# Cross-attention on one core: the loop over pairs written out, semantic scores split by TensorE and ScalarE

### Which function is being tuned?

```python
q = x @ Wq;  k_text = text @ Wk;  v_text = text @ Wv;  ip_k = ip @ Wk_ip;  ip_v = ip @ Wv_ip
text_out = softmax(heads(q) @ heads(k_text).T * scale) @ heads(v_text)
scores = heads(q) @ heads(ip_k).T * scale
text_probs = softmax(q @ k_text.T * scale)            # all channels together
q_sem = text_probs @ text
sem = q_sem @ ip.T * scale                             # 256 x 43 for each image
ip_probs = softmax(scores + 0.5 * sem) * spatial_mask
out = (text_out + ip_probs @ heads(ip_v)) @ Wout + bout + x
```

### Which lines change?

- All ten iterations are written out; DMA addresses and semaphore counts are constants.
- The semantic scores are taken relative to the last image token (the same constant off all image scores of a query, which their softmax cancels), so 42 tokens times 3 parts = 126 rows; the 129th row's DMA and buffer go.
- Their split: before, ScalarE rounds, VectorE subtracts from the PSUM bank into float32, ScalarE rounds again, VectorE and GpSimd write the last parts. Now ScalarE rounds, TensorE subtracts the rounded part in the PSUM bank by a matmul with a selection matrix of -1, ScalarE rounds, TensorE subtracts again, ScalarE writes the pack at the iteration's end.
- The text softmax is scaled by four ScalarE copies, not by one VectorE product. The token products (g_out) move from ScalarE to VectorE, which subtracts the last token.

```diff
-            iteration(0, 0, False, False, True, True)
-            iteration(1, 1, False, True, True, True)
-
-            with eng.Fori(0, PAIRS // 2 - 2) as i:
-                iteration(2 * i + 2, 0, True, True, True, True)
-                iteration(2 * i + 3, 1, True, True, True, True)
...
+            for j in range(PAIRS + 2):
+                iteration(j, j % 2, j >= 2, 1 <= j <= PAIRS, j < PAIRS, j + 1 < PAIRS)
...
-                if nxt:
-                    need(sp, s_low, j + 2)
-                    sem_row(q)
...
+            def less_high(j):
+                need(pe, s_hi, j + 2)
+                pe.matmul(PJ[0][0:R_SEM, :], less[0], sem_step[:, :], start=False, stop=True,
+                          skip_group_check=True).then_inc(s_less_hi, 1)
...
                     if old and n == N_PV - 1:
                         value_products(j, q, n - 1)
+                    if nxt and n == SEM_AT:
+                        less_high(j)
                     if cur and n in VALUES_AT:
                         values(j, q, VALUES_AT.index(n), nxt)
+                    if nxt and n == SEM_AT:
+                        less_middle(j)
...
+            def text_norm(j):
+                need(act, l_recip, j + 2)
+                for t in range(TILES):
+                    done = act.activation(l_exp[:, t, :], l_exp[:, t, :], ACT.Copy, scale=l_rec[:, t:t + 1])
+                done.then_inc(l_normed, 1)
...
             def sem_high(j):
                 need(act, sem_mm, j + 2)
-                need(act, s_pack, j + 1)
-                need(act, s_low, j + 1)
-                act.activation(sem_hi[:, :], PJ[0][:, :], ACT.Copy).then_inc(s_hi, 1)
+                act.activation(sem_step[:, :], PJ[0][0:R_SEM, :], ACT.Copy).then_inc(s_hi, 1)
...
+            def sem_out(j, q, old):
+                need(act, s_less_mid, j + 2)
+                if old:
+                    need(act, st_mm, N_ST * j)
+                act.activation(sempack[q ^ 1][:, :], PJ[0][0:R_SEM, :], ACT.Copy).then_inc(s_pack, 1)
...
-                dve.tensor_tensor(l_exp[:, :, :], l_exp[:, :, :],
-                                  l_rec[:, :].unsqueeze(2).broadcast_to((P, TILES, T)), ALU.mult).then_inc(l_normed, 1)
-
-            def sem_parts(j, q, old):
-
-                need(dve, s_hi, j + 2)
-                need(dve, s_pack, j + 1)
-                need(dve, s_low, j + 1)
-                dve.scalar_tensor_tensor(sem_rest[:, :], sem_hi[:, :], coef[:, 0:1], PJ[0][:, :], ALU.mult,
-                                         ALU.add).then_inc(s_rest, 1)
...
+            def g_out(j, u):
+                need(dve, g_mm, j + 2)
+                need(dve, sem_mm, j + 1)
+                dve.tensor_scalar(g_sb[u][:], PJ[1][0:T, N * u:N * u + NR].unsqueeze(1).broadcast_to((T, 3, NR)),
+                                  PJ[1][0:T, N * u + NR:N * (u + 1)], SCALE * SEM_SCALE,
+                                  ALU.subtract, ALU.mult).then_inc(g_done, 1)
```

More of the change, by code:

```diff
@@ L41 @@
 T, N = 77, 43
+NR = N - 1
+R_SEM = 3 * NR
 TOK = T + N
@@ L61 @@
 R_QK = SLOTS * D
-R_SEM = R_QK
-R_MAX = R_QK + 1
+R_MAX = R_QK
 R_ALL = R_MAX + 6
@@ L84 @@
 BIAS_AT = [5, 5, 6, 9]
-START = "K K K Q0 K Q1 K Q2 G K K L K P K S K K K".split()
+START = "K K K Q0 K Q1 K Q2 G K K L K P K S K S1 K S2 K".split()
 LH = P
@@ L94 @@
 C_COEF = C_ID + P
-C_END = C_COEF + 4
+C_END = C_COEF + 2
 B_ID = 0
@@ L99 @@
 B_SELQ = B_SELT + TOK
-B_END = B_SELQ + HG * N
+B_LESS = B_SELQ + HG * N
+B_END = B_LESS + 2 * P
 def xattn_kernel(nc, xT, xr, ctxT, fside, wq, wk, wkip, wv, wout, bout, cf, cb, krows, out):
@@ L124, in xattn_kernel @@
         sel_t = cbs[:, B_SELT:B_SELT + TOK]
-        sel_q = cbs[:, B_SELQ:B_END]
+        sel_q = cbs[:, B_SELQ:B_LESS]
+        less = [cbs[0:R_SEM, B_LESS + P * i:B_LESS + P * i + R_SEM] for i in range(2)]
         weights_exps = sb("weights_exps", [P, 2 * KC * C], F32)
@@ L154, in xattn_kernel @@
         v_sb = [[sb(f"v_sb{i}{u}", [TOK, 2, CHUNKS * HG, 32], F32) for u in range(2)] for i in range(2)]
[L155 to L160, removed]
+        sempack = [sb(f"sempack{i}", [R_SEM, Q2], BF16) for i in range(2)]
+        g_sb = [sb(f"g_sb{u}", [T, 3, NR], F32) for u in range(2)]
+        sem_step = sb("sem_step", [R_SEM, Q2], BF16)
         l_max = sb("l_max", [P, TILES], F32)
@@ L193, in xattn_kernel @@
         d_qpack = [sem(f"d_qpack{c}") for c in range(3)]
-        d_mrow, d_semrow, d_out = sem("d_mrow"), sem("d_semrow"), sem("d_out")
+        d_mrow, d_out = sem("d_mrow"), sem("d_out")
         k_mm, k_hi, k_rs, k_mid, k_low = (sem(n) for n in ("k_mm", "k_hi", "k_rs", "k_mid", "k_low"))
@@ L204, in xattn_kernel @@
         pT_mm, pT_done, sem_mm = sem("pT_mm"), sem("pT_done"), sem("sem_mm")
-        s_hi, s_rest, s_mid, s_pack, s_low = (sem(n) for n in ("s_hi", "s_rest", "s_mid", "s_pack", "s_low"))
+        s_hi, s_less_hi, s_mid, s_less_mid, s_pack = (
+            sem(n) for n in ("s_hi", "s_less_hi", "s_mid", "s_less_mid", "s_pack"))
         sq_mm, sq_max, sq_sub, sq_exp = sem("sq_mm"), sem("sq_max"), sem("sq_sub"), sem("sq_exp")
@@ L270, in _ @@
             for i in range(2):
-                sp.dma_start(kpack[i][R_SEM:R_ALL, :, :].bitcast(U16), krows).then_inc(d_const, 16)
+                sp.dma_start(kpack[i][R_MAX:R_ALL, :, :].bitcast(U16), krows).then_inc(d_const, 16)
             sp.dma_start(mask_raw[:], fside.rearrange("(a s) -> a s", a=1).broadcast_to((P, S))).then_inc(d_const, 16)
@@ L290, in pack @@
                                  q_parts[0:D * nh, c, Q_PART[s], :]).then_inc(d_qpack[c], 16)
-            def sem_row(q):
-                sp.dma_start(qpack[q ^ 1][R_SEM:R_SEM + 1, :, :],
-                             sem_low[2 * N - 1:2 * N, :].unsqueeze(1).broadcast_to((1, H, Q2))).then_inc(d_semrow, 16)
             for c in range(3):
@@ L302, in _ @@
             sp.dma_start(ctx_sb[1][:], ctxT[1]).then_inc(d_ctx, 16)
-            sp.wait_ge(s_low, 1)
-            sem_row(1)
             sp.wait_ge(k_low, 3 * GROUPS)
@@ L380, in values @@
                 if i == 0:
-                    need(pe, s_rest, j + 1)
+                    need(pe, s_pack, j + 1)
                 elif i == 1:
@@ L439, in semantic, with less_middle @@
                 for u in range(2):
-                    mm = pe.matmul(PJ[0][:, S * u:S * (u + 1)], g_sb[u][:].rearrange("p r n -> p (r n)")[:, 0:P],
-                                   pT_sb[:, S * u:S * (u + 1)], start=True, stop=True, skip_group_check=True)
+                    mm = pe.matmul(PJ[0][0:R_SEM, S * u:S * (u + 1)], g_sb[u][:].rearrange("p r n -> p (r n)"),
+                                   pT_sb[:, S * u:S * (u + 1)], start=(u == 0), stop=False, skip_group_check=True)
                 mm.then_inc(sem_mm, 1)
+            def less_high(j):
+                need(pe, s_hi, j + 2)
+                pe.matmul(PJ[0][0:R_SEM, :], less[0], sem_step[:, :], start=False, stop=True,
+                          skip_group_check=True).then_inc(s_less_hi, 1)
+            def less_middle(j):
+                need(pe, s_mid, j + 2)
+                pe.matmul(PJ[0][0:R_SEM, :], less[1], sem_step[:, :], start=False, stop=True,
+                          skip_group_check=True).then_inc(s_less_mid, 1)
             def logits(j, q, t, g, b):
@@ L450, in logits @@
                 ip = b[:, :].rearrange("p (h t) -> p h t", t=LH)[:, :, T:TOK]
-                return pe.matmul(ip, sempack[q][:, P * t:P * (t + 1)], sel_q.rearrange("p (h n) -> p h n", h=HG),
+                return pe.matmul(ip, sempack[q][:, P * t:P * (t + 1)], sel_q[0:R_SEM].rearrange("p (h n) -> p h n", h=HG),
                                  start=False, stop=True, skip_group_check=True)
@@ L489, in columns @@
                     need(pe, d_mrow, 16 * j)
-                    need(pe, d_semrow, 16 * j)
                 for i in range(2):
                     need(pe, exped, N_ST * (j - 1) + 2 * n + i - 1)
-                    pe.matmul(ST[i][0:TOK, :].rearrange("p (h q) -> p h q", h=2), sel_t,
-                              sempack[q ^ 1][:, S * u:S * (u + 1)].unsqueeze(1).broadcast_to((P, 2, S)),
+                    pe.matmul(ST[i][0:TOK, :].rearrange("p (h q) -> p h q", h=2), sel_t[0:R_SEM],
+                              sempack[q ^ 1][:, S * u:S * (u + 1)].unsqueeze(1).broadcast_to((R_SEM, 2, S)),
                               start=True, stop=False, skip_group_check=True)
@@ L554, in _ @@
                     semantic(-1)
+                elif item == "S1":
+                    less_high(-1)
+                elif item == "S2":
+                    less_middle(-1)
             pe.wait_ge(d_w, 16 * (1 + KC))
@@ L653, in products_out @@
                 act.activation(hs[:, g // 2, S * u:S * (u + 1)], NU[:, 0:S], ACT.Copy).then_inc(hs_done, 1)
[L655 to L659, removed]
             def text_exp(j):
                 need(act, l_maxed, j + 2)
-                need(act, l_normed, j + 1)
+                need(act, pT_mm, j + 1)
                 for t in range(TILES):
```

(76 more changed lines are left out.)

### Where does the old version spend its time?

The page is one execution under the profiler, slowest core; times in us unless marked ns, Lnnn a source line. Parts: engine busy times, 40 slices in busy tenths (PEclk is TensorE's granted clock), DMA queues, the critical chain, the costliest instruction groups (busy, mean ns, idle before and its releaser), DMA issues. The chain is left out here.

```text
span 534.3 us, 10342 instructions
## 1 busy us (share of the span) xinstructions
PE 457.2 (86%) x3440; PEld 282.7 (53%) x3440; DVE 368.0 (69%) x655; ACT 308.9 (58%) x977; POOL 256.1 (48%) x157
## 2 busy tenths in 40 slices
PE   4989976789989997899859986999899988875976
PEld 3658743544746563466436653556465745542534
DVE  0122379979988898489837987489668965896461
ACT  0333438558954894369715982479547953693350
POOL 6332320036775476347716493447744773375040
PEclk9999988899999999799979998899799978999898
DMA  8797204714273246304650358124731462110021
GB/s 320 237 205 166 93 5 98 153 45 147 64 144 90 101 104 139 103 7 153 123 147 21 124 98 163 59 96 103 128 119 61 125 105 58 57 64 9 1 98 50
DMA packets 48208, 55.91 MB, mean 105 GB/s; under 512 B 20990, under 2 KB 39774, under 8 KB 48142
## 3 DMA queue, kind: packets, MB, share of 16 engines
q1 hardware_dynamic: 48156, 55.23, 40.8%
HBM read 23.61 MB, written 5.24 MB: 54 GB/s over the span
## 5 line engine op out<-in xcount | busy, mean ns | idle before, releaser
L239 POOL TENSOR_TENSOR pt<-pt,mask_sb 120x1024 f32<-120x1024 f32 x70 | 165.1, 2361 | 98.5 <-ACT pt L626 98.5
L626 ACT ACTIVATE pt<-ST 120x512 f32<-120x512 f32 x160 | 89.9, 632 | 41.8 <-PE ST L498 41.6
L374 PE MATMUL PJ<-xT_sb,wq_sb 128*128 128x512 f32 (+1 forms) x144 | 73.3, 649 | 8.1 <-DMA xT_sb<-xT 8.1
L777 DVE TENSOR_TENSOR weights_exps<-SQ,m_neg 128x616 f32<-128x616 f32 (+1 forms) x128 | 78.2, 653 | 2.2
L641 ACT ACTIVATE weights_exps<-LG,m_neg 128x77 f32<-128x77 f32 (+1 forms) x256 | 75.7, 336 | 4.5 <-DVE m_neg L762 4.1
L632 ACT ACTIVATE weights_exps<-weights_exps 128x960 f32<-128x960 f32 x64 | 66.4, 1038 | 18.7 <-DVE weights_exps L777 18.5
L761 DVE TENSOR_REDUCE m_neg<-SQ 128x8 f32<-128x616 f32 x64 | 50.8, 794 | 29.1 <-PE SQ L451 26.5
L493 PE MATMUL ST<-sempack,cbs 128*120 128x512 bf16 x160 | 64.9, 406 | 5.7 <-DMA qpack<-mT_sb 5.7
L931 POOL TENSOR_TENSOR q_parts<-rest,q_parts 128x512 bf16<-128x512 f32 (+1 forms) x24 | 27.8, 1157 | 81.9 <-ACT q_parts L619 81.8
L498 PE MATMUL ST<-qpack,kpack 103*120 103x256 bf16 x320 | 64.1, 282 | 0.0
L514 PE MATMUL NU<-pt,v_sb 120*32 120x256 f32 x640 | 52.0, 397 | 11.9 <-POOL pt L239 8.7
(11 more groups left out here) (71 smaller groups left out, 682.3 us busy)
## 6 DMA issues: line engine op xcount, KB each, us to landing
qpack<-q_parts SPq DMA_DIRECT2D x96, 128.0 KB, 4.5
xT_sb<-xT SPq DMA_DIRECT2D x8, 768.0 KB, 6.6
kpack<-k_parts SPq DMA_DIRECT2D x96, 60.0 KB, 3.7
xr_sb<-xr SPq DMA_DIRECT2D x8, 640.0 KB, 5.2
out<-ctx_hs_ob SPq DMA_DIRECT2D x8, 640.0 KB, 3.2
ctx_hs_ob<-ctxT SPq DMA_DIRECT2D x4, 960.0 KB, 5.4
ctx_sb<-ctxT SPq DMA_DIRECT2D x8, 480.0 KB, 3.7
qpack<-q_parts SPq DMA_DIRECT2D x48, 64.0 KB, 2.5
```

Source lines behind the costliest of these rows:

```text
L239: eng.tensor_tensor(pt[n % 2][:, :, :], pt[n % 2][:, :, :], mask_sb[0:TOK, :].unsqueeze(1).broadcast_to((TOK, HG, S)), ALU.mult).then_inc( ...
L374: mm = pe.matmul(PJ[1][0:nr, :], wq_sb[:, k, P * c:P * c + nr], xT_sb[:, k, :], start=(k == 0), stop=(k == 2))
L626: act.activation(pt[n % 2][:, 2 * i:2 * i + 2, :].rearrange("p h q -> p (h q)"), ST[i][0:TOK, :], ACT.Exp).then_inc(exped, 1)
L777: done = dve.tensor_tensor(row_exps[r % 2][:, :, t0:t1], b[:, :, t0:t1], m_neg[:, kind, at].unsqueeze(2).broadcast_to((P, 2 * HG, t1 - t0) ...
```

### How long did it take before?

| what | number |
| --- | --- |
| time, median of 3 runs (lowest to highest) | 539.32 us (539.26 to 540.55) |
| span of the profiled execution | 534.3 us |
| busy: TensorE, VectorE, ScalarE, GpSimd | 457.2, 368.0, 308.9, 256.1 us |
| iterations 1 to 7, each from one transpose of the maxima to the next | 47.28, 51.56, 58.12, 58.41, 61.76, 54.52, 47.88 us |
| mean granted clock of TensorE in them | 1.00, 1.00, 0.94, 0.94, 0.89, 0.94, 0.96 |
| an ACTIVATE of 128x77 (L641) | 336 ns |

### What happened to the run time?

The kernel now needs 4.0% more time.

| | before | after |
| --- | --- | --- |
| time, median of 4 runs each | 539.93 us | 559.49 us (556.81 to 562.40) |
| ratio | | 1.0403, 95% interval 1.0314 to 1.0491 |
| span of the profiled execution | 534.3 us | 555.7 us |
| busy: TensorE, VectorE, ScalarE, GpSimd | 457.2, 368.0, 308.9, 256.1 us | 466.9, 333.2, 318.2, 245.0 us |
| start and iteration 0, up to the transpose of its maxima | 109.93 us | 114.26 us |

The change made the kernel 4% slower. Iteration 1, which was never part of the loop, lost 8.7 us; iterations 2 to 6 lost 6.3 us although the back edge is gone.

What follows compares the result with a forecast made beforehand. TensorE was taken to bound the middle of the run, busy 48.3 of 51.56 us. Minus 20, plus 10, minus 3, plus 3 was given as about 10 to 14 us saved: 527 us, range 514 to 537.

Steps and rivals of the forecast that it cites:

- writing out gives nearly all of the 20 us back: TensorE's loop iterations: back-edge stall, waits for xT and slowed matmuls, together about 20 us, nearly all regained with constant addresses.
- The row with the short issue, 3.88 us: SyncE's DMA queue: six key copies issue in 3.88 us written out, 8.22 with loop-dependent addresses; xT 4 to 5 us earlier.
- 1 us more of wait for the scaling, 0.3 us for the new matmuls, 10 us in all: TensorE, each of eight iterations: 1 us more before the text transposes, 0.3 us for two matmuls awaiting ScalarE; 10 us added.
- VectorE loses 3.5 us of work, but does not set the pace: VectorE, each iteration: some 3.5 us less work, GpSimd 1.2 us less, but neither sets the pace.
- a longer wait brings half clock; I allow one more: TensorE behind a longer wait: clock 0.50, some 3 us, seen in two later iterations; one more allowed, 3 us added.
- The way to slower: TensorE: longer wait drops the clock every iteration, six times 3 us, xT still late by 2 us; about 544 us, slower 0.07.
- The forecast's four terms: Whole kernel: minus 20, plus 10, minus 3 for the 61.76 us iteration's slow end, plus 3; about 10 to 14 us saved.

### Why was the prediction wrong?

The forecast was 527 us with 0.89 for faster; the measured time is 559.49 us, 4.0% slower.

**The main cause.** The change makes TensorE wait longer in every iteration, by more than the stalls that it removes, and half clock behind these waits comes on top. The largest of them stands in front of the transposes of the text probabilities, 3.47 us and not 1.97. With 14 matmuls put into that wait, whose product nobody reads, the clock of iterations 1 to 6 was 1.00, the data came no earlier, and the kernel took 541.86 us, 17.6 us less. At full clock, then, iteration 1 of the changed kernel takes 51.56 us and iterations 2 to 6 take 55.4 us each, where the kernel before took 47.28 and, undisturbed, 51.56: some 23 us more in six iterations. The stalls that went, for xT and at the back edge, are 3.52, 5.74 and 4.54 us, 13.8 together.

The 17.6 us are what half clock costs the changed kernel, but not what the change lost to it. The kernel before ran at half clock too, in iterations 3 to 6, behind its waits for xT, the back edge and twice the transposes; in iterations 1 to 6 that was some 34 us at 0.50, and some 48 us in the changed kernel. The fill took these 48 us away and made the six iterations 18.3 us shorter (346.67 to 328.36), 0.38 us for each us at half clock. By that price, an estimate, the clock accounts for some 5 of the 15.0 us by which the change made the six iterations longer (331.65 to 346.67); plus 23, minus 13.8, plus 5 comes near those 15. The remaining 6 us of the profiled span lie before iteration 1 and behind iteration 6. How long the kernel before would take with the same matmuls in its waits was not tried. The Trainium skill, page "TensorE: Matmul & The Clock Gate", Part 1, section "What's actually happening", says the half rate is the default state and recent activity releases it; the trace agrees, 0.50 behind the wait and 1.00 where it was filled.

**Where the longer wait came from.** Two parts, alone on the written-out loop: the text softmax scaled on ScalarE took the wait from 1.97 to 2.64 us, the token products on VectorE took it to 2.58 us. With the semantic split alone it stayed 1.96. Both together make 3.2 of the 3.47 us. The token products act through program order: VectorE stood 1.68 us in front of them for TensorE's matmuls, though the scores of the next row maxima had been complete 2.0 us before the products began, so its exponents' inputs, ScalarE's exponentials and the text softmax behind them all came later. The same page of the Trainium skill, section "Architectural detail: the array is 16× 32×32, not 1× 128×128", says that VectorE's and ScalarE's queues are strictly first in, first out; the trace agrees, the maxima began at 264.39 us, only behind the products at 263.86.

**Step: "writing out gives nearly all of the 20 us back".** Wrong, by about 16 us, and this was the largest term. The loop written out alone took 534.21 us against 538.45, 4.2 us less (4 to 12 by its interval). I blamed loop-dependent addresses for key copies that took 8.22 us to issue; with constant addresses they took 7.55 and 8.48 us. The xT of iteration 3 was issued only 2.3 us earlier and TensorE had it 8.5 us later, not 6.1. So xT stayed late: three waits of 3.9 to 5.2 us with half clock behind, one of them where the back edge's 5.74 us had hidden it. The row with the short issue, 3.88 us, came from an iteration that has no store of an earlier result; the stretch differed in more than its addresses. Which part of that makes the copies slow was not tried.

**Step: "1 us more of wait for the scaling, 0.3 us for the new matmuls, 10 us in all".** Too small, by about 15 us: the rest of the change costs 25.3 us over the written-out loop. For the scaling the wait was near, 0.67 us, and its time, 2.7 us alone and 4.0 within the change, was under the 8 us counted. What the sum left out are the waits of the other moves: at full clock an iteration with the whole change is 55.4 us, 4.2 more than the 51.15 of the written-out loop. In it are the 1.5 us before the transposes, 0.66 us for VectorE's exponents, 0.35 us for ScalarE's exponentials and 0.69 us for the copy of the row maxima, 3.2 us together; the remaining 1.0 us is spread. Of these the sum had only the first and 0.3 us for the new matmuls.

**Step: "VectorE loses 3.5 us of work, but does not set the pace".** The busy time did fall, from 44 to 38.5 us in an iteration. But VectorE's order of work sets when the exponents' inputs come, and what counted were two instructions of 0.35 us that wait, not the 3.5 us that went.

**Step: "a longer wait brings half clock; I allow one more".** The mechanism was right and so was the price of about 3 us an iteration, but the count was off: it came in all of iterations 1 to 6. The way to slower, 544 us at 0.07, had this drop in every iteration, but with xT still late; in the changed kernel nothing waits for xT, and the time went past it through the longer iterations. The forecast's four terms add up to 10 us saved; the 527 us takes 12.

**Why the parts do not add up.** Iterations 3 to 5 of the written-out loop begin with TensorE waiting 3.9 to 5.2 us for xT. A part that makes the iteration ahead longer shortens that wait, so alone it costs little: with the products on VectorE alone iteration 2 took 54.50 us and not 51.15, and the wait for xT behind it was 0.70 us, where it had been 4.10. The whole change uses the wait up, and then pays. With xT loaded earlier the written-out loop took 527.38 us, while the changed kernel stayed at 562.94: the change costs 35.6 us against a loop without that wait, 25.3 by the medians (about 30 by the ratios) against one with it.

**What stays open.** The split alone came to 540.45 us, 6 us above the written-out loop, with the transposes' wait unchanged and the clock at 0.91 to 0.97 in every iteration from 1 to 6; which share of that is the later row maxima and which the clock was not separated. The clock's share of what the change lost is an estimate, since no kernel without the change was run at full clock throughout.

### What carries over to other kernels?

An instruction moved to a less busy engine is priced by what it waits for there, and by what stands behind it in that engine's order, not by its own duration. Where TensorE already idles some 2 us at a fixed place in each iteration, price another microsecond there with the clock: put unread matmuls into the wait once, and the difference tells waits and clock apart. Do the same to the kernel before, because it may pay for half clock as well, and only the difference of the two belongs to the change. Before a stall is put down to a loop, look for the same copies in a written-out stretch that does all of the same work, and before parts are tried one by one, remove the wait that would swallow them.

### What did the runs show of the hardware that was not expected?

The clock's fall does not follow from one wait's length alone: behind the transposes' wait of 1.96 us it stayed at 1.00 in iterations 1 and 2 of the written-out loop with xT early, and fell in iterations 3 to 6 of the same run (windows of 51.31 us at 1.00 and 54.47 us at 0.94). The same six copies of keys (heads 0 to 7) took 3.8 to 4.8 us to issue in iteration 1, which stores no result, and 6.2 to 9.1 us right behind the store of a result, whatever their addresses. And the copy of the row maxima, which the change moves from partitions 97 to 102 into 96 to 101, held TensorE until 4.8 us after its issue (287.14 to 291.95) where it had been 4.1 us (442.68 to 446.75 in the kernel before); what makes the difference was not tried.
